# A product-key memory whose last tile gathers and multiplies 112 rows instead of 128

## The chip, the core and the metric

The kernel runs on one core of one Trainium2 chip. A core has five engines that run side by side and wait for one another by semaphores: TensorE (PE in the profile, its weight loads PEld), VectorE (DVE), ScalarE (ACT), GpSimd (POOL) and SyncE (SP). Sixteen DMA engines move data between the chip's memory (HBM) and SBUF, the core's working memory of 128 partitions. GpSimd and SyncE issue those transfers. The metric is the device time of one execution in microseconds (us); lower is better.

## The reference

The input is 1250 rows of 512 numbers, a graph over them, and the weights of two layers. The first layer adds a graph convolution and a linear mixing to the rows and then runs a product-key memory; the second runs attention over the graph and a mixture of experts. Only the memory is touched here:

```python
q = (x @ Wq + bq).reshape(-1, N_HEADS, D_KEYS)          # 8 heads, 128 numbers each
s1t, i1 = lax.top_k(s1, TOP_K)                          # 8 best of 256 half-keys, twice
scores, best = lax.top_k(all_scores, TOP_K)             # 8 best of the 64 pairs
indices = jnp.take_along_axis(all_idx, best, axis=-1)   # into a table of 65536 rows
w_d = w_down[indices]
w_u = w_up[indices]
inner = jnp.einsum('bd,bhkd->bhk', x, w_d)
vals = jax.nn.relu(inner) * jax.nn.softmax(scores, axis=-1)
out = jnp.einsum('bhk,bhkd->bd', vals, w_u)
```

So each of the 1250 rows looks up 8 x 8 = 64 table rows, takes the inner product with the first half of each, and sums the second halves with the weights that come out.

## The kernel before, in words

The 1250 rows are cut into NT = 10 tiles of P = 128, one row to a partition. The tenth tile (t = 9) has TAIL = 98 rows of its own; its other 30 partitions hold padding that no output uses. The two tables lie beside each other in HBM as one (`table`, 1024 numbers or 4096 B per row).

The program is a row of stages, each ended by `end_stage` (line 73), a barrier of all engines. `stage_layer0` (line 537) is the second stage. It runs the memory for tile t while it computes the graph convolution of tile t + 2 between. Its work is ordered by code written out for each engine, with a semaphore for each hand-over:

- GpSimd (line 585) issues for every tile, head h and choice k one indirect transfer (line 599): 128 table rows, one to each partition, into a slot of `ring`, which has RING = 16 slots. It waits until VectorE has found the row numbers of a pair of heads (`found`, line 593) and until the slot has been emptied (`slot_free`, line 598). 640 gathers in all, 64 to a tile.
- VectorE's `use` (line 652) waits for the landing of a slot and multiplies its first half with the row of x, sums that along the 512 numbers and scales it (line 659); the sum goes to `inner`. Between the heads it finds the best keys of the pair after next (`tops`, `choose`). Tile 9 has no later tile to prepare, so the last two pairs of heads hold little but these multiplies.
- ScalarE's `diagonals` (line 773) turns a column of `inner` into a diagonal matrix, with a relu.
- TensorE's `accumulate` (line 947) multiplies this diagonal with the second half of the slot, in products of 64 rows each, and frees the slot.
- At the end of a tile ScalarE copies the sums (`keep_sums`, line 779) and VectorE adds them to x (`add_memory`, line 662).

Elsewhere in the program stand transfers of other shapes that the prediction compares: counts of 1280 16-bit numbers per partition on 128 partitions (`edge_counts<-cnt`, line 192), their logarithms as 1280 32-bit numbers on 128 partitions (stored at line 1090, loaded at line 1503), and parts of queries and keys as 1280 32-bit numbers on 64 partitions (stored at line 1098, loaded at line 1496).

Of the kernel before, what the change touches and what calls it, by code (L numbers as in the profile page):

```python
# [20 lines left out]
ALU = mybir.AluOpType  # L21
# [3 lines left out]
P = 128  # L25
N = 1250
NT = -(-N // P)
NP = NT * P
TAIL = N - (NT - 1) * P
D = 512  # L30
# [503 lines left out]
STEPS = HEADS // 2  # L534


def stage_layer0(c, keep, ahead):

    nc, ins = c.nc, c.ins
    kv, deg, own, h_sum, cnt_f = keep  # L540
    ws, wn, keys, bias, gamma = ahead
    with ExitStack() as st:
        sb = lambda n, s, d=F32: st.enter_context(nc.sbuf_tensor("m_" + n, s, d))
        ps = lambda n, s: st.enter_context(nc.psum_tensor("m_" + n, s, F32))
        ring = sb("ring", [P, RING, 2 * D])
# [5 lines left out]
        coming, xT = sb("coming", [P, 2, D]), sb("xT", [P, KC, P])  # L551
# [10 lines left out]
        rows_at = sb("rows_at", [P, HEADS, TOPK], U32)  # L562
        lowest, expo, total = sb("lowest", [P, HEADS]), sb("expo", [P, HEADS, TOPK]), sb("total", [P, HEADS])
        inner, part, rtotal = sb("inner", [P, 2, TOPK]), sb("part", [P, 2, TOPK]), sb("rtotal", [P, 2])
# [6 lines left out]
        s = {n: c.sem("m_" + n) for n in names}  # L571
        s_land = [c.sem(f"m_landed{i}") for i in range(RING)]
# [3 lines left out]
        @block.sync  # L576
        def _(sp):
            sp.dma_start(cnt[:, :], c.counts[2]).then_inc(s["cnt_in"], 16)
            sp.dma_start(wq[:, :, :], ins["Wq"].rearrange("(k p) n -> p k n", p=P)).then_inc(s["w"], 16)
            sp.dma_start(bq[:, :], ins["bqT"]).then_inc(s["w"], 16)  # L580
            for t in range(3, NT):
                sp.wait_ge(s["cnt_f"], t - 2)
                sp.dma_start(cnt[:, :], c.counts[t]).then_inc(s["cnt_in"], 16)

        @block.gpsimd
        def _(pool):
            pool.iota(number_i[:, :], pattern=[[1, TOPK]], base=0, channel_multiplier=0).then_inc(s["number0"], 1)
            pool.wait_ge(s["number0"], 1)
            pool.tensor_copy(number[:, :], number_i[:, :]).then_inc(s["number"], 1)
            for t in range(NT):  # L590
                for h in range(HEADS):
                    if h % 2 == 0:
                        pool.wait_ge(s["found"], t * STEPS + h // 2 + 1)
                    for k in range(TOPK):
                        nth = (t * HEADS + h) * TOPK + k
                        slot = nth % RING
                        if nth >= RING:
                            pool.wait_ge(s["slot_free"], nth - RING + 1)
                        pool.indirect_dma_start(ring[:, slot, :], None, ins["table"],  # L599
                                                bass.IndirectOffsetOnAxis(rows_at[:, h, k:k + 1], 0)).then_inc(s_land[slot], 16)  # L600

        def tops(dve, q):

# [48 lines left out]
        def use(dve, t, h):  # L652

            b = h % 2
            for k in range(TOPK):
                nth = (t * HEADS + h) * TOPK + k
                slot = nth % RING
                dve.wait_ge(s_land[slot], (nth // RING + 1) * 16)
                dve.tensor_tensor_reduce(ring[:, slot, 0:D], ring[:, slot, 0:D], coming[:, t % 2, :], part[:, b, k:k + 1], 0.0,  # L659
                                         ALU.mult, ALU.add, inner[:, b, k:k + 1]).then_inc(s["inner"], 1)  # L660

        def add_memory(dve, t):
            dve.wait_ge(s["summed"], 4 * (t + 1))
# [43 lines left out]
        def _(dve):  # L707
# [13 lines left out]
            for q in range(last_pair + 1):  # L721
                t, j = q // STEPS, q % STEPS
                shares_of(dve, q)
                dve.drain()
                use(dve, t, 2 * j)
                if q + 2 <= last_pair:
                    tops(dve, q + 2)
                if q == 0:
                    layer_sum(dve, 1)
                if j == 0 and t + 1 < NT:  # L730
                    layer_norm(dve, t + 1)
                dve.drain()
                use(dve, t, 2 * j + 1)
                if j == 0 and t > 0:
                    add_memory(dve, t - 1)
                if j == 0 and t + 1 < NT:
                    next_rows(dve, t + 1)
                if q + 2 <= last_pair:
                    dve.drain()
                    choose(dve, q + 2)  # L740
                if j == STEPS - 1 and t + 2 < NT:
                    layer_sum(dve, t + 2)
# [279 lines left out]
def layer0(c):  # L1022

    with ExitStack() as st:
        sb = lambda n, s: st.enter_context(c.nc.sbuf_tensor(n, s, F32))
        keep = sb("kv", [P, KC, D]), sb("deg", [P, NT]), sb("own", [P, KC, P]), sb("h_sum", [P, D]), sb("cnt_f", [P, NP])
        ahead = sb("ws", [P, KC, D]), sb("wn", [P, KC, D]), sb("keys", [P, HEADS, NKEYS]), sb("bias", [P, D]), sb("gamma", [P, D])
        stage_prepare(c, keep, ahead)
        c.end_stage()
        stage_layer0(c, keep, ahead)  # L1030
        c.end_stage()
# [1189 lines left out]
```

## Time and profile before

| | |
|---|---|
| median of 3 runs | 2160.05 us (2157.28 to 2160.52) |
| span of the profiled execution, first to last instruction | 2153.9 us |
| median less this span (outside the first and last instruction) | 6.15 us |
| the gather stage's gathers, first and last issue | 232.7 us and 1081.5 us |
| tile 9, first and last issue | 999.08 us and 1081.53 us |
| start of the next stage | 1095.7 us |
| TensorE / VectorE / GpSimd busy over the span | 1916.5 / 1316.2 / 772.9 us |
| line 599, 640 gathers on GpSimd | 651.4 us busy, 1018 ns each |
| line 659, 640 multiplies on VectorE | 442.4 us busy, 748 ns each |
| bytes moved over the span | 479.65 MB, of which GpSimd's queue 353.16 MB |

The profile gives one execution. An instruction has an engine, a line of the kernel, a duration and, in brackets, the idle time of its engine ahead of it with what ended that idle time. For a transfer, the duration on GpSimd is that of the issue; the time from issue to landing is shown by the view of transfers. The profiled execution's own time is not given apart from its span; the table sets the span beside the median of the runs.

### The profile page before, as it was taken

The numbers are of one execution on the slowest core, as the hardware profiler recorded it, in microseconds if no ns is written. First come the engines' busy times: TensorE is split into PE (matmuls) and PEld (weight loads), VectorE is DVE, ScalarE is ACT, GpSimd is POOL, SyncE is SP. The second block draws the span as 40 slices with busy tenths as digits, with TensorE's granted clock in tenths as the row PEclk, the third lists the DMA queues.
The fourth block names the chain that finished last, engine by engine and source line by source line (L and its number), as shares of the span: only waits on it lengthen the run. The fifth ranks groups of instructions, "written<-read, shape, count | busy, mean of one in ns | idle before, by whom it ended". The sixth has DMA issues, their size and how long they took to land. (4 is left out here: it accounts for less than half of the span.)

```text
span 2153.9 us, 30949 instructions
## 1 busy us (share of the span) xinstructions
PE 1916.5 (89%) x10068; PEld 1077.8 (50%) x10069; DVE 1316.2 (61%) x3826; ACT 738.9 (34%) x1747; POOL 772.9 (36%) x849
## 2 busy tenths in 40 slices
PE   8998897898988978977779999699999866999997
PEld 5343443343443433433234554477777435777775
DVE  5866698898898898988754244467666422111111
ACT  0111344444444444433221232366666211222221
POOL 0000577777777777777700000111110001212111
PEclk9999899998998989989999999899999976999999
DMA  4001699999999999999960154843531243334451
GB/s 163 12 25 61 259 397 407 395 401 405 396 393 401 395 401 401 383 400 393 399 229 0 49 160 158 240 138 119 154 102 62 84 152 140 96 91 117 150 152 29
DMA packets 143181, 479.65 MB, mean 223 GB/s; under 512 B 16590, under 2 KB 17262, under 8 KB 142800
## 3 DMA queue, kind: packets, MB, share of 16 engines
q0 software_dynamic: 99952, 353.16, 43.5%
q1 hardware_dynamic: 43104, 124.95, 17.4%
q8 instruction: 64, 1.05, 0.2%
q14 instruction: 61, 0.50, 0.1%
HBM read 445.93 MB, written 32.11 MB: 222 GB/s over the span
## 5 line engine op out<-in xcount | busy, mean ns | idle before, releaser
L599 POOL DMA_INDIRECT m_ring<-in_table,m_rows_at x640 | 651.4, 1018 | 221.3 <-issue 141.3
L960 PE MATMUL m_acc<-m_ring,m_diag 64*64 64x512 f32 x2560 | 425.5, 680 | 123.9 <-ACT m_diag L776 123.5
L659 DVE CUSTOM_DVE_ANT_0 m_ring<-m_ring,m_coming,m_part 128x512 f32<-128x512 f32 x640 | 442.4, 748 | 45.2 <-DMA m_ring<-in_table,m_rows_at 35.4
L960 PEld LDWEIGHTS m_acc<-m_ring,m_diag 64*64 64x64 f32 x2560 | 137.7, 147 | 375.5 <-ACT m_diag L776 277.0
L776 ACT ACTIVATE m_diag<-m_eye,m_inner 128x64 f32<-128x64 f32 x640 | 221.9, 347 | 280.3 <-DVE m_inner L659 279.2
L1595 DVE CUSTOM_DVE_ANT_0 a_prob<-a_psS,xnT 128x1250 f32<-128x1250 f32 x80 | 116.8, 1460 | 102.4 <-PE a_psS L1532 102.4
L2100 PEld LDWEIGHTS e_psU<-e_rowsT,x_w 128*128 128x128 f32 x1472 | 170.5, 194 | 14.2 <-issue 14.2
L2100 PE MATMUL e_psU<-e_rowsT,x_w 128*128 128x128 f32 x1472 | 170.9, 278 | 2.9 <-DMA x_w<-in_we 1.8
L2109 PE MATMUL e_psY<-x_w,e_hT 128*128 128x512 f32 x368 | 161.7, 592 | 0.0
L1518 POOL DMA_DIRECT2D a_q<-qk_parts x80 | 43.1, 540 | 257.4 <-PE a_psS L1532 257.0
L1532 PE MATMUL a_psS<-a_k,a_q 128*128 128x512 f32 (+1 forms) x480 | 116.5, 379 | 20.9 <-DMA a_k<-qk_parts 16.9
L1632 ACT ACTIVATE a_prob<-a_prob,a_low 128x1250 f32<-128x1250 f32 x80 | 107.3, 1341 | 75.2 <-DVE a_low L1599 75.2
L2122 ACT ACT_TABLE_LOAD x23 | 29.5, 1283 | 257.9 <-PE e_psU L2100 257.9
L2129 DVE COPY e_rowsT<-e_psT 128x512 f32<-128x512 f32 x24 | 16.6, 692 | 155.5 <-PE e_psT L2086 155.5
L927 PEld LDWEIGHTS m_psQ<-m_xT,m_wq 128*128 128x128 f32 x640 | 79.8, 196 | 63.1 <-issue 63.1
L1532 PEld LDWEIGHTS a_psS<-a_k,a_q 128*128 128x128 f32 x480 | 79.7, 191 | 62.3 <-issue 33.8
L2109 PEld LDWEIGHTS e_psY<-x_w,e_hT 128*128 128x128 f32 x368 | 68.1, 190 | 77.0 <-issue 71.5
L2134 DVE TENSOR_TENSOR e_y<-e_psY,x_be 128x512 f32<-128x512 f32 x23 | 15.9, 691 | 146.8 <-PE e_psY L2109 146.8
L1543 PE MATMUL a_psT<-ident,a_prob 128*128 128x128 f32 x800 | 102.7, 276 | 1.1 <-ACT a_prob L1632 1.1
L1556 PE MATMUL a_psU<-a_pT,v 128*64 128x256 f32 x800 | 103.3, 389 | 0.0
L284 DVE TENSOR_SCALAR hot_src<-node_id,edges 125x1280 bf16<-125x1280 f16 x184 | 100.6, 547 | 0.0
L927 PE MATMUL m_psQ<-m_xT,m_wq 128*128 128x128 f32 x640 | 94.6, 293 | 0.8 <-ACT m_xT L771 0.8
(347 smaller groups left out, 2638.5 us busy)
## 6 DMA issues: line engine op xcount, KB each, us to landing
x_w<-in_we SPq DMA_DIRECT2D x16, 2048.0 KB, 10.4
xnT<-edge_log_counts SPq DMA_DIRECT2D x40, 640.0 KB, 3.9
m_ring<-in_table,m_rows_at POOLq DMA_INDIRECT x640, 6.7
qk_parts<-t_parts SPq DMA_DIRECT2D x32, 320.0 KB, 4.3
a_k<-qk_parts SPq DMA_DIRECT2D x32, 320.0 KB, 9.7
edge_log_counts<-t_log_cnt SPq DMA_DIRECT2D x10, 640.0 KB, 3.6
a_q<-qk_parts POOLq DMA_DIRECT2D x80, 64.0 KB, 2.1
edge_counts<-cnt SPq DMA_DIRECT2D x10, 320.0 KB, 2.1
```

What stands on the lines that cost most here:

```text
L599: pool.indirect_dma_start(ring[:, slot, :], None, ins["table"], bass.IndirectOffsetOnAxis(rows_at[:, h, k:k + 1], 0)).then_inc(s_land[slot ...
L659: dve.tensor_tensor_reduce(ring[:, slot, 0:D], ring[:, slot, 0:D], coming[:, t % 2, :], part[:, b, k:k + 1], 0.0, ALU.mult, ALU.add, inner ...
L776: act.activation(diag[:, h % 2 * TOPK + k, :], eye2[:, :], ACT.Relu, scale=inner[:, h % 2, k:k + 1]).then_inc(s["diag"], 1)
L927: mm = pe.matmul(psQ[:, b, 0:P], wq[:, k, h * P:(h + 1) * P], xT[:, k, :], start=k == 0, stop=k == KC - 1)
L960: mm = pe.matmul(acc[to, i, :], diag[rows, h % 2 * TOPK + k, :], ring[rows, nth % RING, D:2 * D], start=h == 0 and k < 2, stop=h == HEADS ...
L1532: mm = pe.matmul(psS[:, a:a + width], q[:, n % 4, :], k[:, m % 2, h, part, a:a + width], start=part == 0, stop=part == 1)
L1543: mm = pe.transpose(psT[:, piece, (x - a) * P:(x - a + 1) * P], prob[:, n % 2, x * P:(x + 1) * P], c.ident[:, :])
L1556: mm = pe.matmul(psU[64 * h:64 * h + 64, 0:2 * P], v[:, x, (2 * m + h) * 64:(2 * m + h + 1) * 64], pT[:, g % 2, x, h, :, :].rearrange("p t ...
L1595: dve.tensor_tensor_reduce(prob[:, n % 2, 0:N], psS[:, 0:N], log_cnt[:, u % 4, 0:N], -1.0, 3e38, ALU.add, ALU.min, low[:, n % 2:n % 2 + 1])
L1632: act.activation(prob[:, n % 2, 0:N], prob[:, n % 2, 0:N], ACT.Exp, bias=low[:, n % 2:n % 2 + 1], scale=-1.0, accum_out=den[:, n % 8:n % 8 ...
L2100: mm = pe.matmul(psU[:, m, :], w1[:, b, k, m * P:(m + 1) * P], rowsT[:, k, :], start=k == 0, stop=k == KC - 1)
L2109: mm = pe.matmul(psY[:, :], hT[:, m, :], w2[:, b, m, :], start=m == 0, stop=m == HC - 1)
```

## The change

A new helper says how many rows a tile gathers: 128, and for the last tile 98 rounded up to a multiple of 16, so 112. The 64 gathers of tile 9 then write partitions 0 to 111 of their slots, and the 64 multiplies run over these partitions. Partitions 112 to 127 keep what tile 8 left there. ScalarE's diagonals and TensorE's products still run over all 128 partitions. In the built program GpSimd's one row of 640 gathers of 128 x 1024 becomes 576 of 128 x 1024 and 64 of 112 x 1024; no instruction is added, removed or moved.

```diff
+def gathered(t):
+
+    return P if t < NT - 1 else -(-TAIL // 16) * 16
+
...
-                        pool.indirect_dma_start(ring[:, slot, :], None, ins["table"],
-                                                bass.IndirectOffsetOnAxis(rows_at[:, h, k:k + 1], 0)).then_inc(s_land[slot], 16)
+                        r = gathered(t)
+                        pool.indirect_dma_start(ring[0:r, slot, :], None, ins["table"],
+                                                bass.IndirectOffsetOnAxis(rows_at[0:r, h, k:k + 1], 0)).then_inc(s_land[slot], 16)
...
-                dve.tensor_tensor_reduce(ring[:, slot, 0:D], ring[:, slot, 0:D], coming[:, t % 2, :], part[:, b, k:k + 1], 0.0,
-                                         ALU.mult, ALU.add, inner[:, b, k:k + 1]).then_inc(s["inner"], 1)
+                r = gathered(t)
+                dve.tensor_tensor_reduce(ring[0:r, slot, 0:D], ring[0:r, slot, 0:D], coming[0:r, t % 2, :], part[0:r, b, k:k + 1], 0.0,
+                                         ALU.mult, ALU.add, inner[0:r, b, k:k + 1]).then_inc(s["inner"], 1)
```

## Rows read from the trace of the kernel before

**Rows 1.** Timeline, end of the gather stage: start us, us, engine, line, operation.

```profile
1093.97 0.69 DVE L666 TENSOR_TENSOR x_rows<-x_rows,m_sums 128x512 f32<-128x512 f32 x1
...
1095.71 0.38 SPq L1073 DMA_DIRECT2D t_wqk<-in_mix_qkT  x1
1095.72 0.53 POOL L1121 MEMSET t_kq<- 128x512 f32 x1 [13.25 <-POOLq L78]
1095.72 1.28 ACT L107 ACT_TABLE_LOAD   x1 [2.55 <-PEq L78]
```

**Rows 2.** Busy time by window: tile 8, then tile 9 in two parts.

```profile
core 0: us, PE busy (x) PEld busy (x) DVE busy (x) ACT busy (x) POOL busy (x), PEclk, DMA share, GB/s
900.00:999.00 99.00, 80.67 (x464) 36.06 (x456) 88.95 (x303) 38.95 (x115) 75.49 (x75) 0.91 1.01 395
999.00:1060.00 61.00, 45.67 (x234) 16.52 (x232) 50.24 (x169) 21.31 (x67) 47.20 (x46) 0.89 1.01 394
1060.00:1081.00 21.00, 17.17 (x66) 3.11 (x64) 12.33 (x35) 5.56 (x16) 15.82 (x18) 1.00 1.02 406
```

**Rows 3.** Line 599, GpSimd's gathers: duration ns min/median/max; issue to landing.

```profile
L599 POOL DMA_INDIRECT m_ring<-in_table,m_rows_at x640: 935/956/1456, 232.7 to 1081.5; - x160
...
DMA to landing us min/median/max: 4.6/6.7/8.3
```

**Rows 4.** Groups by line, GpSimd: tile 9's 64 gathers, then the last 19.

```profile
L599 POOL DMA_INDIRECT m_ring<-in_table,m_rows_at x64 | 64.2, 1003 | 19.5 <-issue 12.8 <-PE m_acc L960 6.7
...
L599 POOL DMA_INDIRECT m_ring<-in_table,m_rows_at x19 | 17.9, 941 | 5.8 <-issue 3.7 <-PE m_acc L960 2.1
```

**Rows 5.** Timeline of tile 9: gathers issued (POOL), landed ones used (DVE).

```profile
999.08 1.04 POOL L599 DMA_INDIRECT m_ring<-in_table,m_rows_at  x1 [0.30 <-issue]
...
1060.37 0.94 POOL L599 DMA_INDIRECT m_ring<-in_table,m_rows_at  x1 [0.30 <-issue]
...
1062.95 0.75 DVE L659 CUSTOM_DVE_ANT_0 m_ring<-m_ring,m_coming,m_part 128x512 f32<-128x512 f32 x1 [0.52 <-DMA m_ring<-in_table,m_rows_at]
...
1081.53 0.94 POOL L599 DMA_INDIRECT m_ring<-in_table,m_rows_at  x1 [0.30 <-issue]
...
1088.41 0.75 DVE L659 CUSTOM_DVE_ANT_0 m_ring<-m_ring,m_coming,m_part 128x512 f32<-128x512 f32 x1 [0.45 <-DMA m_ring<-in_table,m_rows_at]
```

**Rows 6.** DMA issues at 232.7, 999.1 and 1080.3 us: last figure, us to landing.

```profile
m_ring<-in_table,m_rows_at POOLq DMA_INDIRECT x1, 4.6
...
m_ring<-in_table,m_rows_at POOLq DMA_INDIRECT x1, 6.1
...
m_ring<-in_table,m_rows_at POOLq DMA_INDIRECT x1, 6.9
```

**Rows 7.** DMA issues by shape, whole span; then first issues at 1199.0 and 1348.9.

```profile
xnT<-edge_log_counts SPq DMA_DIRECT2D x40, 640.0 KB, 3.9
...
edge_log_counts<-t_log_cnt SPq DMA_DIRECT2D x10, 640.0 KB, 3.6
...
edge_counts<-cnt SPq DMA_DIRECT2D x10, 320.0 KB, 2.1
...
DMA to landing us min/median/max: 3.7/3.9/15.1
...
qk_parts<-t_parts SPq DMA_DIRECT2D x1, 320.0 KB, 3.4
...
a_k<-qk_parts SPq DMA_DIRECT2D x1, 320.0 KB, 3.6
```

**Rows 8.** GpSimd's other transfers by line, all of 128 rows, ns min/median/max.

```profile
L1518 POOL DMA_DIRECT2D a_q<-qk_parts x80: 537/537/604, 1349.4 to 1649.0; - x80
...
L2061 POOL DMA_INDIRECT e_rows<-norm_rows,e_at x23: 974/1012/1020, 1804.2 to 2121.4; - x23
...
L2067 POOL DMA_INDIRECT out<-e_y,e_to x23: 1581/1597/1642, 1824.4 to 2144.3; - x23
```

**Rows 9.** Groups by line, VectorE, tile 9: the multiply.

```profile
L659 DVE CUSTOM_DVE_ANT_0 m_ring<-m_ring,m_coming,m_part 128x512 f32<-128x512 f32 x64 | 46.0, 749 | 17.0 <-DMA m_ring<-in_table,m_rows_at 16.3
```

## The prediction

> **What bounds the kernel now.** Only the gather stage is touched, so I read its part of the trace, not the whole page. The chain that ended last is no help: it reaches back only into the last stage, the experts. The gather stage ends in a barrier, so what its end gains or loses arrives whole at the end of the kernel: in the timeline, memory tile 9's last work is VectorE's second add, 1093.97 to 1094.66, and SyncE, GpSimd and ScalarE start the next stage within 0.02 us of each other at 1095.7 [rows 1].
>
> First the windows. In every stretch of the stage the DMA engines are full (share 1.01 to 1.02, 394 to 406 GB/s), with GpSimd busy about 0.76 of the time and VectorE 0.9, then 0.59 at the end [rows 2]. So transfers look like the limit, and GpSimd, which issues them, looks close behind.
>
> Then GpSimd's own line: 640 gathers, 935 to 1456 ns each, a median of 6.7 us from issue to landing [rows 3]. The 64 of tile 9 average 1003 ns with about 0.30 us between them; the last 19 average 941 ns [rows 4]. GpSimd never waits longer than that 0.30 us [rows 4], so no full ring holds it.
>
> Then the timeline of tile 9. It issues its first gather at 999.08 and its last at 1081.53: 82.45 us over 63 steps, 1.309 us a step. From 1060.37 to 1081.53 there are 17 steps of 1.245 us [rows 5]. On the receiving side VectorE starts on a landed gather at 1062.95 and on the last at 1088.41, 20 steps of 1.273 us, and before each it waits about 0.5 us for the transfer [rows 5]. Landings (1.273) are slower than issues (1.245): the transfers set the pace there, and the queue grows. Issue to landing is 4.6 us for the stage's first gather, when nothing is queued, 6.1 us for tile 9's first and 6.9 us for its second to last [rows 6].
>
> So tile 9 costs, from its first landing (999.08 + 6.1 = 1005.2) to its last (1088.4), 83.2 us over 63 steps: 1.321 us each. Behind the last landing follows a fixed tail of about 7 us to the barrier (one multiply, one diagonal, matmuls, four copies, two adds) [rows 1, 5].
>
> **The change part by part.** Out of each of tile 9's 64 gathers 16 rows of 4096 B go: 64 x 16 x 4096 B = 4.19 MB. At 406 GB/s [rows 2] that is 10.3 us of transfer. The number of instructions, their order, waits and semaphores stay. What the removal is worth depends on three costs that the trace shows only for 128 rows, so I bound each.
>
> *The transfer.* If it goes by total bytes, a step falls from 1.273 to 7/8 of it, 1.114, and the tile's 83.2 us by up to 10.4. If it goes by what one partition, or one group of partitions, receives, nothing falls, since each remaining partition still receives its 4096 B. The trace has transfers that tell these apart [rows 7]. A 128-partition store of 2560 B per partition (320 KB) lands in 2.1 us. A 128-partition store of 5120 B per partition (640 KB) takes 3.6, the load of that shape 3.9 (3.7 at best). A 64-partition store of 5120 B per partition, again 320 KB, takes 3.4 as the first of its group, the 64-partition load 3.6. So 64 partitions take about as long as 128 with the same bytes per partition, and well over 2.1 us with the same total bytes. Transfers here follow the bytes per partition (or per group of partitions) and not the total. That speaks for no gain. It is not proof for 112 rows: 64 is half of the partitions, and neighbours were queued behind those transfers.
>
> [...]
>
> I take the bytes per partition: 1.273 us stays. What can still be gained is the difference between the tile's mean step, 1.321, and that: 63 x 0.048 = 3.0 us at most, if a shorter issue keeps the queue filled better, and nothing at least. I take 1.2, nearer to nothing.
>
> *The issue on GpSimd.* If all of an issue's 1003 ns is per row, 16 of 128 rows are 125 ns and 64 of them 8.0 us; if none is, 0. The other GpSimd transfers don't help: 537 ns for a plain one, about 1012 for the other gather, about 1597 for an accumulating scatter, all of 128 rows [rows 8]. The spread between them says that the work per row counts, so I take half, 4 us. In the forecast it is hidden by the landings, which are the slower side at 1.273 us.
>
> [...]
>
> *The multiply on VectorE.* 64 operations of about 749 ns [rows 9]. They process 512 elements per partition, and partitions 112 to 127 run beside the others: 0. Were it proportional to rows, each would lose 94 ns, hidden behind the 0.5 us wait for the transfer; only the last one is uncovered, 0.1 us.
>
> *ScalarE and TensorE* still handle 128 rows, the last 16 with old values that belong to no node: 0.
>
> *A wait that grows:* none is added. If transfers got faster than issues, VectorE, ScalarE and TensorE would follow: VectorE is busy 12.33 of 21 us in the tail [rows 2].
>
> Sum for the forecast: 0 to 3.0 us off, 1.2 taken. The profiled span is 2153.9 us; the median of the runs shown is 2160.05, 6.15 more, which lies outside the span and stays. 2153.9 - 1.2 = 2152.7 for the span, 2160.05 - 1.2 = 2158.9 for the median.
>
> **The rivals.**
>
> *Both fall with the rows.* Transfers follow total bytes, and part of the issue is per row. Then issues set the pace: with all of it per row 8.0 us, plus the queue that drains (6.9 back to the 4.6 us of an unqueued gather, 2.3 us), 10.3; the transfers allow 10.4. With half, 4.0 + 2.3 = 6.3. So 2149.7 to 2153.8, middle 2151.8. For it: 394 to 406 GB/s with every engine full looks like a limit on bytes. Against it: the 64-partition transfers.
>
> *Only the transfer falls.* GpSimd's issue has no part per row, its schedule stays at 82.45 us, and only the queue drains: 2.3 us, 2157.8. For it: issues at 1.245 us are within 2% of the landings already.
>
> [...]
>
> *The change does nothing of what it says:* the gather still moves 128 rows. The built program has 112 on 64 of GpSimd's rows, so 1 in 100; it would give 2160.
>
> [...]
>
> **How the numbers follow.** Forecast (step stays) 0.47, only the transfer falls 0.10, both fall 0.27, slower 0.15, nothing 0.01. A measurement of this kernel can tell about 0.2%, 4.3 us, from no change. Both fall is beyond that in nearly all of its course (0.26), and the forecast reaches there hardly ever, with noise (0.02): faster 0.28. Slower: 0.15 of its rival, a few parts of which stay under 4.3 us, and noise: 0.15. The rest, 0.57, is no change. Range: the forecast alone is 2157 to 2160; to hold eight in ten it takes in both-fall down to 2151 and the slower case up to 2164, which leaves out the last microsecond of the one and the dearer half of the other.
>
> **What would show it.** In the changed kernel's tail: VectorE's multiply steps at about 1.27 us with waits still ahead of them, and 112 x 4096 B over 1.273 us, about 360 GB/s instead of 406, say that the step stayed. About 1.11 to 1.2 us at near 400 GB/s, with the last gather landing about 5 us after its issue, says that transfers fell. GpSimd's mean ns of a gather against 941 and 1003 gives its share per row directly: 823 would be all of it, 941 none. [...] The stage's end, 1095.7, should move by the same microseconds as the total; if it doesn't, something behind the barrier took them and I was wrong about that.

## The result, and the profile after

The changed kernel takes 2189.26 us (median of 4 runs, 2182.15 to 2194.58) against 2159.86 us for the kernel before (4 runs, 2157.28 to 2160.52): a ratio of 1.0135, 95% interval 1.0112 to 1.0158. It moves 4.19 MB less and is 29.4 us slower. Forecast were 2158.9 us, no change, in a range that ended at 2164.

The first view is the timeline of memory tile 9 in the changed kernel (start us, duration us, engine, line, operation; in brackets the idle time before it and what ended it). Six lines are added above the gather and seven above the multiply, so the gather is L605, the multiply L666, the next stage's first load L1080.

```profile
1069.10 0.92 POOL L605 DMA_INDIRECT m_ring<-in_table,m_rows_at  x1 [5.21 <-PE m_acc L967]
...
1085.93 0.75 DVE L666 CUSTOM_DVE_ANT_0 m_ring<-m_ring,m_coming,m_part 112x512 f32<-112x512 f32 x1 [1.02 <-DMA m_ring<-in_table,m_rows_at]
...
1087.70 0.75 DVE L666 CUSTOM_DVE_ANT_0 m_ring<-m_ring,m_coming,m_part 112x512 f32<-112x512 f32 x1 [1.01 <-DMA m_ring<-in_table,m_rows_at]
...
1089.47 0.75 DVE L666 CUSTOM_DVE_ANT_0 m_ring<-m_ring,m_coming,m_part 112x512 f32<-112x512 f32 x1 [1.01 <-DMA m_ring<-in_table,m_rows_at]
...
1092.02 0.92 POOL L605 DMA_INDIRECT m_ring<-in_table,m_rows_at  x1 [0.85 <-PE m_acc L967]
...
1116.41 0.75 DVE L666 CUSTOM_DVE_ANT_0 m_ring<-m_ring,m_coming,m_part 112x512 f32<-112x512 f32 x1 [0.34 <-DMA m_ring<-in_table,m_rows_at]
...
1121.96 0.69 DVE L673 TENSOR_TENSOR x_rows<-x_rows,m_sums 128x512 f32<-128x512 f32 x1
1123.72 0.38 SPq L1080 DMA_DIRECT2D t_wqk<-in_mix_qkT  x1
```

VectorE's multiply still lasts 0.75 us, but around 1087 us one starts every 1.77 us (1.273 in [rows 5]), and the wait for the transfer ahead of it has doubled from about 0.5 to 1.0 us. The last landed gather is used at 1116.41 instead of 1088.41, and the next stage starts at 1123.72 instead of 1095.71 [rows 1]: 28.0 us later. The tail between these two is 7.3 us in both kernels. So the loss lies whole in the landings of tile 9. The first gather of the tile is issued at 997.43 and lands 9.1 us later, at 1006.5; to the last multiply it is 109.9 us over 63 steps, 1.744 us each, against 83.2 us and 1.321. That is 26.7 of the 28.0 us; the rest is the first landing, 1.3 us later than in the kernel before.

The windows of the same stretches as [rows 2] (tile 8, then tile 9 in three parts; a busy time for each engine, then the granted clock, the DMA share and GB/s):

```profile
core 0: us, PE busy (x) PEld busy (x) DVE busy (x) ACT busy (x) POOL busy (x), PEclk, DMA share, GB/s
900.00:999.00 99.00, 78.32 (x446) 33.39 (x448) 87.85 (x295) 38.85 (x115) 76.25 (x75) 0.96 1.01 395
999.00:1060.00 61.00, 42.11 (x192) 13.88 (x188) 40.02 (x130) 16.83 (x52) 46.72 (x45) 0.87 1.04 268
1060.00:1092.00 32.00, 18.80 (x72) 3.81 (x68) 16.89 (x54) 6.59 (x21) 16.35 (x18) 0.95 1.04 254
```

Tile 8, untouched, runs as before at 395 GB/s. In tile 9 the DMA engines are busier than ever, 1.04 instead of 1.01, and carry 254 to 268 GB/s instead of 394 to 406. They are full, and yet a third of the bytes is missing: each packet (one row of a gather, 4 KB) takes longer. The share adds up the times of the packets as a part of 16 engines' span, so at 1.04 some of them overlap. The DMA view of 30 us inside tile 9 (1030 to 1060 us) gives the size of the loss, first of the kernel before, then of the changed one (packets by size, then the gathers' queue: packets, MB, share of 16 engines):

```profile
DMA packets 3249, 11.84 MB, mean 395 GB/s; under 512 B 363, under 2 KB 363, under 8 KB 3246
...
q0 software_dynamic: 3246, 11.81, 100.4%
```

```profile
DMA packets 2185, 7.84 MB, mean 261 GB/s; under 512 B 274, under 2 KB 274, under 8 KB 2183
...
q0 software_dynamic: 2183, 7.82, 103.4%
```

Without the packets under 512 B, 3246 - 363 = 2883 rows of 4 KB shared 1.004 x 16 x 30 us: 167 ns a row. After, 2183 - 274 = 1909 rows shared 1.034 x 16 x 30 us: 260 ns. Times 7, which is 112 rows over 16 engines, that is 1.82 us a gather, times 8 before 1.34; the measured steps are 1.76 (112 x 4096 B at 261 GB/s) and 1.33. This is the same window in other units and no second proof. (The small packets' own time is left in, so the figures per row are a little high.)

GpSimd's line shows what follows, from 999 to 1093 us. First its group, then its waits for TensorE (us in total, times, longest), of the changed kernel and of the kernel before (999 to 1082 us):

```profile
L605 POOL DMA_INDIRECT m_ring<-in_table,m_rows_at x63 | 64.0, 1016 | 30.2 <-PE m_acc L967 17.7 <-issue 12.5
```

```profile
POOL m_ring L605 <- PE m_acc L967: 17.7, 22, 5.2
```

```profile
POOL m_ring L599 <- PE m_acc L960: 6.7, 22, 0.3
```

Before, GpSimd never waited for a slot longer than its usual 0.30 us. Now the same 22 waits take 17.7 instead of 6.7 us and up to 5.2 us at once: the ring is full, and TensorE has to free a slot first. That is no cause of its own: the last gather lands 24.4 us after its issue (6.9 in [rows 6]), so GpSimd is still far ahead of the landings.

### The profile page after: what moved, and what is told of

It reads as the page before. It is cut to its first block and busy times, and to the rows that moved or that the text cites. A ratio compares the mean times of both kernels' runs of the same rounds, so it can differ in the third digit from the quotient of the medians.

```text
span 2185.4 us, 30949 instructions
## 1 busy us (share of the span) xinstructions
PE 1925.2 (88%) x10068; PEld 1074.4 (49%) x10069; DVE 1317.4 (60%) x3826; ACT 739.4 (34%) x1747; POOL 775.5 (35%) x849
## 2 busy tenths in 40 slices
DMA packets 142157, 475.46 MB, mean 218 GB/s; under 512 B 16590, under 2 KB 17262, under 8 KB 141776
## 3 DMA queue, kind: packets, MB, share of 16 engines
q1 hardware_dynamic: 43104, 124.95, 17.2%
## 5 line engine op out<-in xcount | busy, mean ns | idle before, releaser
L605 POOL DMA_INDIRECT m_ring<-in_table,m_rows_at x640 | 654.1, 1022 | 228.8 <-issue 142.9
L967 PE MATMUL m_acc<-m_ring,m_diag 64*64 64x512 f32 x2560 | 433.1, 676 | 146.3 <-ACT m_diag L783 146.0
L666 DVE CUSTOM_DVE_ANT_0 m_ring<-m_ring,m_coming,m_part 128x512 f32<-128x512 f32 (+1 forms) x640 | 443.5, 748 | 73.1 <-DMA m_ring<-in_table,m_rows_at 63.4
L1539 PE MATMUL a_psS<-a_k,a_q 128*128 128x512 f32 (+1 forms) x480 | 116.9, 380 | 21.3 <-DMA a_k<-qk_parts 17.2
L1550 PEld LDWEIGHTS a_psT<-ident,a_prob 128*128 128x128 f32 x800 | 89.3, 142 | 10.1 <-ACT a_prob L1639 6.2
```

The lines of the kernel that those rows point to most:

```text
L605: pool.indirect_dma_start(ring[0:r, slot, :], None, ins["table"], bass.IndirectOffsetOnAxis(rows_at[0:r, h, k:k + 1], 0)).then_inc(s_land[ ...
L666: dve.tensor_tensor_reduce(ring[0:r, slot, 0:D], ring[0:r, slot, 0:D], coming[0:r, t % 2, :], part[0:r, b, k:k + 1], 0.0, ALU.mult, ALU.ad ...
L967: mm = pe.matmul(acc[to, i, :], diag[rows, h % 2 * TOPK + k, :], ring[rows, nth % RING, D:2 * D], start=h == 0 and k < 2, stop=h == HEADS ...
L1539: mm = pe.matmul(psS[:, a:a + width], q[:, n % 4, :], k[:, m % 2, h, part, a:a + width], start=part == 0, stop=part == 1)
L1550: mm = pe.transpose(psT[:, piece, (x - a) * P:(x - a + 1) * P], prob[:, n % 2, x * P:(x + 1) * P], c.ident[:, :])
```

## The experiments

Every kernel below is the changed one with one line edited, so its diff is against the changed kernel. `gathered(t)` gives the rows of tile t's gathers and multiplies. The stage's length in the table runs, in the timeline, from the first gather's issue to the next stage's first load; the step is rows x 4096 B over the GB/s of the window 1030 to 1060 us, and the packet time is worked out as above from the same window.

| kernel | rows gathered / multiplied in tile 9 | us | stage, us | GB/s | DMA share of the queue | step, us | ns a packet |
|---|---|---|---|---|---|---|---|
| before | 128 / 128 | 2159.86 | 863.0 | 395 | 1.004 | 1.33 | 167 |
| after | 112 / 112 | 2189.26 | 891.9 | 261 | 1.034 | 1.76 | 260 |
| e1 | 128 / 112 | 2157.57 | 861.0 | 407 | 1.022 | 1.29 | 165 |
| e2 | 112 / 128 | 2182.85 | 886.3 | 282 | 1.031 | 1.63 | 241 |
| e3 | 98 / 98 | 2185.05 | 889.1 | 230 | 1.036 | 1.75 | 296 |
| e4, tiles 1 to 9 | 112 / 112 | 2408.39 | 1110.4 | 270 | 1.031 | 1.70 | 251 |
| e5 | 96 / 96 | 2172.97 | 873.5 | 273 | 1.032 | 1.44 | 249 |
| e6 | 80 / 80 | 2167.43 | 868.4 | 235 | 1.038 | 1.39 | 290 |
| e7 | 64 / 64 | 2159.05 | 862.5 | 206 | 1.005 | 1.27 | 321 |
| e8 | 16 / 16 | 2150.42 | 852.8 | 53 | 0.195 | 1.24 | 249 |
| e9 | 120 / 120 | 2201.85 | 902.2 | 257 | 1.031 | 1.91 | 264 |
| e10 | 48 / 48 | 2158.76 | 860.3 | 154 | 1.043 | 1.28 | 444 |

e1 is timed over 10 runs beside 13 of the kernel before (median 2158.16), e2 to e10 are one run each, with 2158.16, 2157.99 or 2155.91 us for the kernel before on the same chip.

Two theories in the expectations are about the transfer alone. 'Rate' gives every gather that is not of 128 rows one lower rate. 'Shares' gives each count a packet time of its own, above that of 128 rows. The cause behind it, DMA engines that hold one another up by the way the rows are dealt to them, was the author's guess and no run shows it; the times and packet times expected by 'shares' are no more than the author's estimates. Rows or packets per engine are the count over 16 engines, a mean.

**Which half of the change: e1 and e2.** e1 gathers 128 rows and multiplies 112:

```diff
-                        r = gathered(t)
+                        r = P
                         pool.indirect_dma_start(ring[0:r, slot, :], None, ins["table"],
```

> Tile 9 gathers all 128 rows and multiplies 112. [...] Theory 'rate': any gather that is not of 128 rows moves at the 255 GB/s seen after the change, wherever its rows lie. Both are about the transfer alone and expect the time of before within 0.2% (2156 to 2164 us), a landing step of 1.27 us at the end of tile 9 and an end of the stage near 1095 us. Theory 'multiply': VectorE's 112-row form, or the hand-over after it, costs the 29 us. It expects about 2189 us.

Measured: a ratio of 0.9998 to the kernel before, interval 0.9988 to 1.0007. e2 gathers 112 rows and multiplies 128, the last 16 with old values:

```diff
-                r = gathered(t)
+                r = P
                 dve.tensor_tensor_reduce(ring[0:r, slot, 0:D], ring[0:r, slot, 0:D], coming[0:r, t % 2, :], part[0:r, b, k:k + 1], 0.0,
```

> Tile 9 gathers 112 rows and multiplies all 128 (the last 16 rows of a slot hold what tile 8 left). 'Shares' and 'rate': as after the change, 2182 to 2195 us, landing steps of 1.73 to 1.85 us, GpSimd's issue near 920 ns. 'Multiply': the time of before, about 2160 us.

Measured: 2182.85 us, 24.7 over the kernel before on the same chip and inside the changed kernel's own spread. The theory that the shorter multiply costs the time falls by both runs: the gather alone does it. VectorE's groups agree: in the changed kernel, from 1000 to 1117 us, the multiply lasts 751 ns against 749 in [rows 9], and its idle time is the transfer's.

```profile
L666 DVE CUSTOM_DVE_ANT_0 m_ring<-m_ring,m_coming,m_part 112x512 f32<-112x512 f32 (+1 forms) x68 | 50.2, 751 | 47.4 <-DMA m_ring<-in_table,m_rows_at 46.8
```

**Only the last tile, or every gather: e4.**

```diff
-    return P if t < NT - 1 else -(-TAIL // 16) * 16
+    return P if t == 0 else -(-TAIL // 16) * 16
```

> Tiles 1 to 9 gather and multiply 112 rows; this leaves out the memory of the last 16 rows of tiles 1 to 8. 'Shares' and 'rate', which are about every such gather: 576 x (1.78 - 1.327) = 261 us over before, about 2420 us, with 250 to 260 GB/s through the whole stage and TensorE, ScalarE and VectorE waiting. A theory by which the loss belongs to tile 9 alone (its start behind tile 8's queue, or its lack of other work) expects about 2190 us.

Measured: 2408.39 us, 250.2 more than before on 576 gathers, 0.434 us each; the changed kernel pays 29.4 us on 64, 0.459 each. So nothing about tile 9, its place at the end or its list of rows matters. The page's GB/s of 40 slices (54.6 us a slice in the changed kernel, 60.2 in e4) shows the same stretch of the stage, first of the changed kernel, then of e4:

```profile
GB/s 161 12 25 69 281 396 404 399 397 407 397 394 403 395 401 396 395 395 307 255 254 1 48 100 202 222 124 141 151 115 62 67 165 111 96 115 110 143 160 29
```

```profile
GB/s 146 17 23 69 399 311 261 263 276 258 265 263 276 259 259 272 280 268 266 259 261 266 167 0 66 179 190 163 149 149 106 56 84 127 170 105 69 115 204 31
```

Some 394 to 407 GB/s fall to about 255 in tile 9 alone in the first, and to 258 to 280 from the second tile on in the other.

**What about 112: e3, e5, e6, e7, e8, then e9 and e10.** All are the same line with another number:

```diff
-    return P if t < NT - 1 else -(-TAIL // 16) * 16
+    return P if t < NT - 1 else TAIL
```

TAIL is 98 (e3). The others have 96, 80, 64, 16, 120 and 48 in its place.

> Tile 9 gathers and multiplies its own 98 rows, without the rounding up to 112. 'Rate': 98 x 4096 B at 255 GB/s is 1.574 us a step, 63 x (1.574 - 1.321) = 16 us over before, about 2176 us. [...]

98 rows have a step as long as 112 (1.75 us), though they carry an eighth fewer bytes: 230 GB/s. A theory of one lower rate in GB/s for everything but 128 rows falls here. 'Shares' had estimated a step near 1.7 to 1.8 us and 2184 to 2192 us; the run took 2185.05. The packets differ too, first e3, then e5, the run with 96 rows:

```profile
DMA packets 2216, 6.91 MB, mean 230 GB/s; under 512 B 535, under 2 KB 535, under 8 KB 2213
...
q0 software_dynamic: 2213, 6.88, 103.6%
```

```profile
DMA packets 2324, 8.19 MB, mean 273 GB/s; under 512 B 331, under 2 KB 331, under 8 KB 2321
...
q0 software_dynamic: 2321, 8.15, 103.2%
```

96 rows make 20.8 gathers in 30 us at 1.44 us, with 331 small packets: 16 each. 98 rows make 17.2, with 535: some 31 each, by a window that cuts gathers at its ends. The page counts the packets of the whole execution, first after the change, then e3:

```profile
DMA packets 142157, 475.46 MB, mean 218 GB/s; under 512 B 16590, under 2 KB 17262, under 8 KB 141776
```

```profile
DMA packets 142157, 471.79 MB, mean 216 GB/s; under 512 B 17486, under 2 KB 18158, under 8 KB 141776
```

The 64 gathers of 98 rows make 17486 - 16590 = 896 small packets more than those of 112, so 14 more each or 30 in all, and altogether just as many packets. 14 is what 98 lacks to 112. With 120 rows (e9) the page has 17102, 512 more or 8 for each gather, which is what 120 lacks to 128, and 143181 packets in all, as many as with 128; 16, 64, 80 and 96 rows have 16590 like 112 and 128. So the two counts tried that 16 doesn't divide move in as many packets as the next multiple of 16, and 98 rows have the step of 112 (1.75 and 1.76 us): two rows more than 96 cost 0.31 us.

> Tile 9 gathers and multiplies 96 rows (six per DMA engine); this leaves out the memory of its last two nodes. 'Rate' as it stands after the runs so far, one mean packet time of 267 ns for every gather that is not of 128 rows: six packets an engine, 1.60 us a step, 63 x (1.60 - 1.32) = 18 us over before, about 2176 us. [...]

> Tile 9 gathers and multiplies 80 rows (five per engine); this leaves out the memory of its nodes 80 to 97. 'Rate': five packets of 267 ns, 1.33 us a step, the time of before, 2156 to 2162 us. [...]

> Tile 9 gathers and multiplies 64 rows (four per engine); this leaves out the memory of its nodes 64 to 97. Half the bytes of before. 'Rate': four packets of 267 ns are 1.07 us, GpSimd's issue (about 1.2 us) sets the step and the queue empties: 2150 to 2155 us, packets near 267 ns or less, DMA share 0.9 or less. [...]

> Tile 9 gathers and multiplies 16 rows (one per engine); this leaves out the memory of its nodes 16 to 97. GpSimd's issue sets the step in either theory, about 2150 us; the packets tell. 'Rate': 267 ns or less for each. [...] GpSimd's issue, 941 ns at 128 rows and 920 at 112, falls to about 790 ns if it goes on by 1.3 ns a row, and stays at 920 if that was no slope.

At 96 rows both theories had asked for a longer step (1.60 us by 'rate', 1.5 to 1.75 by 'shares') than the 1.44 us that came. 'Rate' falls a second time at 80 and 64 rows: it had asked for the time of before at 80, and for packets of at most 267 ns at 64, where 'shares' had named the 310 to 320 ns that came nearly (321). At 80 'shares' had estimated a step of 1.42 to 1.6 us and 2165 to 2176 us; 1.39 and 2167.43 came. Below 98 the stage gets shorter with the rows, but not in proportion to them: 96 rows still lose about 15 us, 80 lose 9, and only 64, half the bytes, come back to the time of 128. The DMA view of 64 rows:

```profile
DMA packets 1881, 6.19 MB, mean 206 GB/s; under 512 B 375, under 2 KB 375, under 8 KB 1878
...
q0 software_dynamic: 1878, 6.16, 100.5%
```

The engines are as full as with 128 rows (1.005), at half the GB/s: a row takes 321 ns, nearly twice 167. The step, 1.27 us, is that of 128 rows. So half the partitions with the same bytes per partition take the same time, as the 64-partition transfers of [rows 7] had said. The step alone would not show it, since GpSimd's own issues come at about that pace: over tile 9, 1.29 us a step with 64 rows and 1.25 with 48. But the gathers land 7.5 and 7.8 us (median) after their issue, against 2.6 us with 16 rows, so a queue stands before the engines, and the transfers are not the faster side.

e8, with seven eighths of the rows gone, is only 7.6 us faster than the kernel before. Here the transfers have stopped to matter (share 0.195, landing 2.6 us after issue) and GpSimd's issues set the pace. That bounds what any cut of rows tried here could have brought. Its packets come out at 249 ns, on engines that are busy a fifth of the time, so e8 says nothing about the packets of full engines, and does not part 'rate' (267 ns or less) from 'shares'.

e9 and e10 were to part two theories that were left. One, "smooth", says that the loss shrinks steadily as the count nears 128, and that fewer rows always go faster. The other, "shares", now says that 128 alone has the short packet time and that no other count gets closer to it by being near 128 or by being small.

> Tile 9 gathers and multiplies 120 rows; nothing of the 98 nodes is left out. [...] The rival 'smooth': the loss shrinks as the count nears 128, midway between 112 and 128 rows the step is about 1.5 us, 2172 us. [...]

> Tile 9 gathers and multiplies 48 rows (three per engine); this leaves out the memory of its nodes 48 to 97. [...] 'Smooth', by which fewer rows always go faster: packets below 322 ns, DMA share about 0.75, 2152 us.

The DMA view of 120 rows, then of 48:

```profile
DMA packets 2246, 7.71 MB, mean 257 GB/s; under 512 B 370, under 2 KB 370, under 8 KB 2243
...
q0 software_dynamic: 2243, 7.67, 103.1%
```

```profile
DMA packets 1505, 4.63 MB, mean 154 GB/s; under 512 B 376, under 2 KB 376, under 8 KB 1503
...
q0 software_dynamic: 1503, 4.62, 104.3%
```

"Smooth" falls: 120 rows, the nearest to 128, are the slowest of all the counts in tile 9 (2201.85 us, step 1.91; "smooth" had asked for 2172 and 1.5), and 48 rows have packets of 444 ns, longer than 64's 321, with the step still at 1.28. "Shares" had estimated 350 to 430 ns for 48, so its direction held and the size was slightly low. For 120 its time (2188 to 2233 us) and step (1.8 to 2.5) held, but it had asked for packets of about 318 ns, and 264 came: it overstates that one. That these estimates came near does not show their cause.

What is shown: the gather's row count alone sets the loss, the engines stay full, and the packet time depends on the count in a way that is neither bytes nor one rate. What is not shown: why. The trace names neither the engine nor the partition of a packet, so neither how the rows are dealt to the engines nor whether these hinder one another was seen.

## Why the prediction was wrong, point by point

**What bounds the stage: right.** Landings, not issues, set tile 9's pace; VectorE waited for them in both kernels, and the barrier passed the stage's end on: 28.0 us between the two profiles, 29.4 between the medians.

**The transfer: the step that failed.** The prediction let the landing step stay at 1.273 us, because every remaining partition still receives its 4096 B. Measured were 1.744 us over the tile (1.321 before), and 1.77 around 1087 us. Taken was a gain of 1.2 us on this term; it was a loss of 26.7. The premise is not false, it is incomplete: with 128, 64 and 48 rows the step is 1.27 to 1.33 us whatever the bytes (395, 206 and 154 GB/s), and with a queue before the engines in all three, so bytes per partition do look like a floor. But the transfers of 64 and 128 partitions in [rows 7] could not show what a count between the two does, and the prediction said only that 64 is half of the partitions, and went on with the floor as the cost.

**The slower side: right in kind, priced too low and thought too unlikely.** It had a chance of 0.15, and the range's upper end of 2164 left out the dearer half of it. Its price was the author's estimate: 8.0 us for 10% on the step, and 48 us at the far end, for the factor of 1.6 between the 3.4 and 2.1 us of the 320 KB stores [rows 7]. Measured is 32% on the tile's mean step (1.744 over 1.321), 26.7 us, between these two. What spoke against it, several gathers in flight, so that an engine that is ahead has other work, does not help. The engines did find other work, the share stayed at 1.04, and each piece of it took longer (260 ns against 167). The two signs of this side, a mean step above 1.39 us (4.3 us lost over 63 steps) and issue-to-landing far beyond 6.9, both appeared (1.744 and 24.4). Its cause was the author's guess, DMA engines that hold one another up; no run shows that. What the runs show in its place is a packet time that changes with the count: 264, 260, 296, 249, 290, 321 and 444 ns for 120, 112, 98, 96, 80, 64 and 48 rows, against 167 for 128.

**Both fall, and only the transfer falls: out.** Neither total bytes nor issues set the step.

**The issue on GpSimd: mis-sized, without effect.** Half per row was taken, 62 ns for 16 rows. Of the two means that the prediction named [rows 4], that of the last 19 gathers fell from 941 ns to 921 and that of the tile rose from 1003 to 1016, so they don't give the share per row. The shortest gather fell from 935 ns [rows 3] to 914, and with 16 rows to 835. First the changed kernel's line (duration ns min/median/max), then that of e8:

```profile
L605 POOL DMA_INDIRECT m_ring<-in_table,m_rows_at x640: 914/962/1463, 231.8 to 1092.0; - x160
...
DMA to landing us min/median/max: 4.7/6.7/26.6
```

```profile
L605 POOL DMA_INDIRECT m_ring<-in_table,m_rows_at x640: 835/966/1458, 235.1 to 1078.0; - x160
```

(935 - 835) / 112 rows is 0.9 ns a row: 14 ns for 16 rows by this, 21 by the changed kernel's own line, a quarter to a third of what was taken. By this slope some 820 ns would be left at no rows, an estimate. The counts that 16 doesn't divide lie off this line: 934 ns for 98 rows (e3) and 933 for 120 (e9).

**The multiply at nothing: right,** by e1 and by 751 ns against 749. **No added wait: wrong in its letter.** No wait was written, but the one on `slot_free`, whose waits in tile 9 had come to 6.7 us [rows 4], now held GpSimd for 17.7 us. It costs nothing beside the late landings that fill the ring.

**The span.** It grew by 31.5 us (2153.9 to 2185.4), the stage's end by 28.0. The work behind the barrier took 1061.7 us in this profile and 1058.2 in the one before, but it lies between 1058.2 and 1062.1 over all the runs, those with no lost time too; these 3.5 us are the spread of one execution.

## What to carry to other kernels

Trimming the partition count of a DMA is not free because it moves fewer bytes: here every count tried from 80 to 120 rows was slower than 128, and 64 and 48 merely equal, so a count that isn't the full one is worth a run of its own before it is kept. Read a full DMA share together with GB/s or the time of a packet: 1.00 at 395 GB/s and 1.03 at 257 look alike in the share, and only one is good throughput. In this kernel no count tried that covers the 98 nodes (98, 112, 120) beat the kernel before, so all 128 rows stay.

## What the runs showed of the hardware

- An indirect gather of 4 KB rows landed at 395 to 407 GB/s with 128 partitions, and at 257 (120), 261 to 282 (112) and 230 (98), with engines full in all of them (share 1.00 to 1.04). A step of 120 rows took 1.91 us, of 128 rows 1.29 to 1.33.
- A gather to 64 or 48 partitions took as long as one to 128 (1.27 and 1.28 us), with packets of 321 and 444 ns instead of 167; GpSimd's issues come at about the same pace there.
- The two counts tried that 16 doesn't divide moved in as many packets as the next multiple of 16: 98 rows wrote 30 small packets for each gather and 120 wrote 24, where 96 and 112 wrote 16. The step of 98 rows was that of 112 in the changed kernel (1.75 and 1.76 us), 0.31 us longer than that of 96.
- GpSimd's issue of such a gather is nearly all fixed: 835 ns at its shortest for 16 rows, 914 for 112, 935 for 128.
